# The order in which PSUM evictions walk their elements, in a DLRM tower with gathers and one-hot lookups

## The chip, the cores and the metric

One Trainium2 chip, of which one core runs the kernel. The metric is device time in microseconds, lower is better. Engines are called as in the profile: PE is TensorE, ACT is ScalarE, DVE is VectorE, POOL is GpSimd and SP is SyncE.

## The reference

A batch of 512 rows has 26 categorical features and one dense vector of 128 elements. Each feature is looked up in its table (125000, 12500, 1250 or 1000 rows of 128 float32). The 27 vectors of a row are multiplied with each other, the 351 products of different pairs and the dense vector go through three layers:

```python
combined = jnp.concatenate([sparse_x, dense_x[:, None, :]], axis=1)   # 512 x 27 x 128
interact = jnp.einsum('bfd,bgd->bfg', combined, combined)
z = interact[:, _TRIU_I, _TRIU_J]                                     # pairs f < g
h = jnp.concatenate([z, r_dense_x], axis=1)                           # 351 + 128
h = jnp.maximum(h @ W_top1 + b_top1, 0.0)                             # 512
h = jnp.maximum(h @ W_top2 + b_top2, 0.0)                             # 256
y = h @ W_top3                                                        # 1
```

## The kernel before

The batch is cut into four tiles of 128 rows. A vector of a feature is called a slot; there are 27, in the order: 19 gathered ones, 7 one-hot ones, the dense one. Everything ends in `combined_t`, an SBUF tensor with the 128 elements of a vector on the partitions and, along a partition, tile, k (32), j (4) and slot (32 places, 27 used), the slot innermost. Row j*32 + k of a tile is at [k, j]. So two neighbouring slots of a row are 4 bytes apart, two values of j 128 bytes, and two values of k 512 bytes.

**Gathered slots.** POOL issues 76 indirect DMAs (L355), one for each tile and slot, each of 128 table rows, in the order of the tiles. The slots are in six groups of 4, 4, 4, 4, 2 and 1. PE transposes a group into one of two PSUM banks (L610), and ACT evicts it into `combined_t` (L420). The gathers of tiles 2 and 3 reuse the room of tiles 0 and 1 and wait for their transposes.

**One-hot slots.** For the seven tables of 1000 rows the whole table is loaded; it is split into a rounded part and the rest (L368 on ACT, L469 on DVE), one-hot matrices are built (L485 on DVE, the last of a table by L380 and L385 on ACT), and PE multiplies them (L595, L597) into a bank of 512 columns, one for each row of the batch. ACT evicts it into the slot of all four tiles (L403), and puts the dense slot there from SBUF (L414).

**Dots.** A tile's products are made in four spans of two PSUM banks (`dot_span`, two of them in turn). A matmul (L631) takes four rows of the batch at once, 128 columns of `combined_t` against 4 x 26, and leaves on the diagonal blocks the 27 x 26 products of each row; eight matmuls fill a span. `move_dots` copies the diagonal blocks to `pairs` (27 used partitions in each of four quadrants, 7 chunks, 128 rows): for each j and each quadrant q one instruction of 27 partitions, with 8 rows times 7 columns (5 for the last quadrant). DVE copies j = 0 and 1 (L284), ACT j = 2 and 3 (L431), so each does eight copies a span. A span's PSUM is free once both have copied. `pairs` has the row of the batch innermost, so two columns of one row are 512 bytes apart there, and 8 rows are 32 adjacent bytes.

**Layers.** After a tile's spans ACT rounds `pairs` (L439, three parts) and DVE makes the rest (L507). PE does layer 1 as three products per chunk (L571, L572, L575), ACT the relu (L450, L455), PE turns the result (L659, L670), DVE copies it (L526, L543), PE does layer 2 (L678, L691), DVE the last dot product (L535, L537, L549). The last step turns `y` into four rows of 128 and stores them.

**Order.** `plan()` writes out one list of steps, and each engine does its own share of it in that order, joined by semaphores only. Transposes of the next tile lie between the spans and the parts of layer 1 of a tile. In the last tile the steps are: layer 1 of tile 2, with one group of transposes after each of its parts, the last two groups after the last part, `turn` of tile 2, the four spans of tile 3 with nothing between them, then the layers of tile 3.

Each eviction is one instruction whose output and input are walked in the same order of loops; that order is given by the `rearrange` of the two operands.

Of the kernel before, what the change touches and what calls it, by code (L numbers as in the profile page):

```python
# [24 lines left out]
B, D, P = 512, 128, 128  # L25
TILES = B // P
# [16 lines left out]
QUADS = P // QUAD  # L43
# [6 lines left out]
BANK_GROUPS = 4  # L50
SPAN_BANKS = 2
# [17 lines left out]
def quad_cols(q):  # L69
    return min(QCOLS, COLS - q * QCOLS)  # L70
# [75 lines left out]
def dlrm_kernel(nc, ids, hot_ids, dense_t, tables, w_pairs, w_dense, w2, b2, w3, out):  # L146
# [4 lines left out]
    with ExitStack() as ctx:  # L151
        def sb(name, shape, dt=f32):
            return ctx.enter_context(nc.sbuf_tensor(name, shape, dt))

        def pb(name, banks=1):
            return ctx.enter_context(nc.psum_tensor(name, [P, banks * BANK], f32))
# [20 lines left out]
        combined_t = sb("combined_t", [P, TILES, QUAD, QUADS, QUAD])  # L177
# [21 lines left out]
        slot_banks = [pb(f"slot_bank{i}") for i in range(2)]  # L199
# [38 lines left out]

        def hot_slot(i):

            return combined_t[:, :, :, :, i].rearrange("p t k j -> p t j k")

        def by_batch(ap):

            return ap.rearrange("p (t j k) -> p t j k", t=TILES, j=QUADS)


        def group_no(t, g):

            return t * n_groups + g  # L250
# [5 lines left out]
        def table_parts(i):  # L256
            half = CHUNKS[i] // 2 * D
            return [(0, half), (half, CHUNKS[i] * D)] if i == 0 else [(0, CHUNKS[i] * D)]
# [12 lines left out]
        def move_dots(copy, t, m, quads):  # L271


            span = dot_spans[(t * SPANS + m) % 2][:].rearrange("p (b n) -> p b n", b=SPAN_BANKS)
            for j in quads:
                for q in range(QUADS):
                    n = quad_cols(q)
                    at = q * QCOLS + j * COLS
                    src = span[j * QUAD:j * QUAD + SLOTS, :, 0:BANK_GROUPS * QUADS * COLS].rearrange(
                        "p b (k c) -> p b k c", k=BANK_GROUPS)[:, :, :, at:at + n]  # L280
                    k = j * QUAD + m * SPAN_ROWS
                    dst = pairs[q * QUAD:q * QUAD + SLOTS, 0:n, k:k + SPAN_ROWS].rearrange(
                        "p c (b k) -> p b k c", b=SPAN_BANKS)
                    last = copy(dst, src)  # L284
            return last

# [73 lines left out]
        @block.scalar  # L360
        def _(act):
            def split_table(i):

                act.wait_ge(table_in[i % TABLE_RING], 32 * (i // TABLE_RING + 1))
                if i >= TABLE_RING:
                    act.wait_ge(hot_used, hot_before[i - TABLE_RING + 1])
                for lo, hi in table_parts(i):
                    act.activation(table_hi[:, i % TABLE_RING, lo:hi], table_raw[:, i % TABLE_RING, lo:hi],  # L368
                                   ACT.Copy).then_inc(table_hi_done, 1)

            def last_one_hot(i):

                if i == 0:
                    act.wait_ge(last_rows_done, len(row_numbers))
                else:
                    act.wait_ge(last_hot_built, i)
                m = hot_before[i + 1] - 1
                w = sorted(row_numbers).index(CHUNKS[i])
                act.wait_ge(hot_ids_in[i % IDB_RING], 16 * (i // IDB_RING + 1))
                act.activation(distance[:], hot_ids_b[:, i % IDB_RING, :], ACT.Abs,  # L380
                               bias=last_rows[:, w:w + 1]).then_inc(distance_done, 1)
                if m >= HOT_RING:
                    act.wait_ge(hot_used, m - HOT_RING + 1)
                act.wait_ge(distance_done, i + 1)
                act.activation(one_hot[:, m % HOT_RING, :], distance[:], ACT.Relu,  # L385
                               bias=1.0, scale=-1.0).then_inc(last_hot_built, 1)

            act.wait_ge(rows_numbered, len(row_numbers))
            for n, c in enumerate(row_numbers):
                act.activation(last_rows[:, n:n + 1], row_numbers[c][:, c - 1:c], ACT.Copy,  # L390
                               scale=-1.0).then_inc(last_rows_done, 1)
            last_one_hot(0)
            for i in range(TABLE_RING):
                split_table(i)

            for step in STEPS:
                kind, i = step[0], step[1]
                if kind == "hot" and i >= 1:
                    last_one_hot(i)
                elif kind == "hot_slot":  # L400

                    act.wait_ge(hot_used, hot_before[i + 1])
                    act.activation(hot_slot(N_GATHERED + i),  # L403
                                   by_batch(hot_banks[i % 2][:]),
                                   ACT.Copy).then_inc(hot_slot_filled, 1)
                    if i + TABLE_RING < N_HOT:
                        split_table(i + TABLE_RING)
                elif kind == "x_hi":

                    act.wait_ge(x_in, 16)  # L410
                    act.activation(x_hi[:], x_t[:], ACT.Copy).then_inc(x_hi_done, 1)
                elif kind == "x_slot":

                    act.activation(hot_slot(SLOTS - 1), by_batch(x_t[:]), ACT.Copy).then_inc(x_slot_done, 1)  # L414
                elif kind == "transpose":

                    lo, hi = GROUPS[step[2]]
                    n, g = group_no(i, step[2]), hi - lo
                    act.wait_ge(transposed, n + 1)
                    act.activation(combined_t[:, i, :, :, lo:hi].rearrange("p k j g -> p g j k"),  # L420
                                   slot_banks[n % 2][:, 0:g * P].rearrange("p (g j k) -> p g j k", g=g, j=QUADS),
                                   ACT.Copy).then_inc(slots_filled, 1)
                elif kind == "dots":

                    m = step[2]
                    act.wait_ge(dot_span_full, i * SPANS + m + 1)
                    if m == 0 and i == 0:
                        act.wait_ge(pads_done, 3)
                    elif m == 0:
                        act.wait_ge(pairs_lo_done, PARTS * i)  # L430
                    move_dots(lambda d, a: act.activation(d, a, ACT.Copy), i, m, (2, 3)).then_inc(moved_act, 1)  # L431
                elif kind == "split":

                    act.wait_ge(moved_act, SPANS * (i + 1))
                    act.wait_ge(moved_dve, SPANS * (i + 1))
                    if i >= 2:
                        act.wait_ge(h1_full, i - 1)
                    for lo, hi in PAIR_PARTS:
                        act.activation(pairs_hi[:, i % 2, lo:hi, :], pairs[:, lo:hi, :],  # L439
                                       ACT.Copy).then_inc(pairs_hi_done, 1)  # L440
                elif kind == "weights_hi":

                    act.wait_ge(w1_in[i], 16)
                    act.activation(w1_hi[:, i, :], w1_raw[:, W_PLACES[i], :], ACT.Copy).then_inc(w1_hi_done, 1)
                elif kind == "layer1" and step[2] == len(L1_PARTS) - 1:

                    act.wait_ge(h1_full, i + 1)
                    if i >= 2:
                        act.wait_ge(h1t_full, i - 1)
                    act.activation(h1[:, i % 2, :], h_bank[:], ACT.Relu).then_inc(h1_done, 1)  # L450
                elif kind == "last_layer1":

                    act.wait_ge(h1_full, TILES + i)
                    act.wait_ge(h1t_full, TILES - 2)
                    act.activation(h1[:, (TILES - 1) % 2, i * HALF:(i + 1) * HALF], h_halves[i][:, 0:HALF],  # L455
                                   ACT.Relu).then_inc(h1_done, 1)

        @block.vector
        def _(dve):
# [14 lines left out]
            for step in STEPS:  # L474
# [19 lines left out]
                elif kind == "dots":  # L494
# [5 lines left out]
                    elif m == 0:  # L500
                        dve.wait_ge(pairs_lo_done, PARTS * i)
                    move_dots(dve.tensor_copy, i, m, (0, 1)).then_inc(moved_dve, 1)
                elif kind == "split":

# [236 lines left out]
```

## Time and profile before

| | |
|---|---|
| median of 3 runs | 138.16 us (137.9 to 138.63) |
| the profiled execution's own time | 137.04 us |
| its span, from the first instruction to the last | 135.2 us |
| busy: PE | 109.7 us, 81% |
| busy: ACT | 89.4 us, 66% |
| busy: POOL | 83.6 us, 62% |
| busy: DVE | 79.8 us, 59% |
| L420, evictions of transposes, 24 | 20.5 us |
| L431, pair copies on ACT, 128 | 32.7 us |
| L284, pair copies on DVE, 128 | 31.0 us |
| L403, evictions of hot slots, 7 | 4.3 + 3.4 us |
| mean granted clock of PE | 0.962 |

A row of the profile names the line, the engine and the operation, then output and input with partitions x elements; the means are of one instruction. The span lies inside the execution's own time, which is 1.8 us longer. Busy time is not the path: an engine can be busy beside another that is later.

### The profile page before, as it was taken

The numbers are of one execution on the slowest core, as the hardware profiler recorded it, in microseconds if no ns is written. First come the engines' busy times: TensorE is split into PE (matmuls) and PEld (weight loads), VectorE is DVE, ScalarE is ACT, GpSimd is POOL, SyncE is SP. The second block draws the span as 40 slices with busy tenths as digits, with TensorE's granted clock in tenths as the row PEclk, the third lists the DMA queues.
The fourth block names the chain that finished last, engine by engine and source line by source line (L and its number), as shares of the span: only waits on it lengthen the run. The fifth ranks groups of instructions, "written<-read, shape, count | busy, mean of one in ns | idle before, by whom it ended". The sixth has DMA issues, their size and how long they took to land.

```text
span 135.2 us, 1985 instructions
## 1 busy us (share of the span) xinstructions
PE 109.7 (81%) x641; PEld 92.4 (68%) x641; DVE 79.8 (59%) x227; ACT 89.4 (66%) x210; POOL 83.6 (62%) x83
## 2 busy tenths in 40 slices
PE   5908973969859498966299999879999999898992
PEld 5807751846738387955278989668997778787980
DVE  6066293897674895679830699600896603987222
ACT  4070336689786999999744699864899763997110
POOL 3787878888778889787878777777877810000000
PEclk9985699999999999999959999999999999999999
DMA  3797675667799247921212111211221200000000
GB/s 63 202 248 182 187 220 152 159 190 193 153 252 295 75 133 231 273 82 40 58 39 58 57 40 58 62 40 58 58 56 44 61 24 0 0 5 0 0 0 1
DMA packets 6694, 13.69 MB, mean 101 GB/s; under 512 B 1794, under 2 KB 2566, under 8 KB 6684
## 3 DMA queue, kind: packets, MB, share of 16 engines
q1 hardware_dynamic: 4252, 8.58, 23.3%
q0 software_dynamic: 2432, 4.99, 13.1%
q8 instruction: 5, 0.08, 0.3%
q14 instruction: 5, 0.04, 0.1%
HBM read 13.56 MB, written 0.00 MB: 100 GB/s over the span
## 4 chain that ended last, share of the span: by engine, by line
PE 48%; ACT 19%; DMA 14%; issue 9%; DVE 6%; SPq 2%; ACTq 0%
PE dot_span L631 15%; DMA arrivals<-tbl 14%; ACT pairs L431 10%; PE h_bank L571 5%; PE h_bank L575 5%; PE h_bank L572 5%; PE slot_bank L610 4%; DVE pairs L284 4%; ACT combined_t L420 4%; PE ht_bank L595 3%; PE ht_bank L597 3%; PE h_bank L595 2%; PE h_bank L597 2%; ACT one_hot L385 1%; DVE one_hot L485 1%
## 5 line engine op out<-in xcount | busy, mean ns | idle before, releaser
L355 POOL DMA_INDIRECT gathered<-tbl,idx x76 | 82.9, 1090 | 24.1 <-issue 22.2
L284 DVE COPY pairs<-dot_span 27x56 f32<-27x56 f32 (+1 forms) x128 | 31.0, 242 | 17.9 <-PE dot_span L631 16.0
L431 ACT ACTIVATE pairs<-dot_span 27x56 f32<-27x56 f32 (+1 forms) x128 | 32.7, 256 | 6.5 <-PE dot_span L631 4.8
L631 PE MATMUL dot_span<-combined_t 128*128 128x104 f32 x256 | 31.4, 276 | 3.0 <-DVE pairs L284 1.3
L631 PEld LDWEIGHTS dot_span<-combined_t 128*128 128x128 f32 x256 | 29.8, 192 | 5.0 <-DVE pairs L284 3.9
L420 ACT ACTIVATE combined_t<-slot_bank 128x512 f32<-128x512 f32 (+2 forms) x24 | 20.5, 899 | 5.4 <-PE slot_bank L610 5.3
L485 DVE TENSOR_SCALAR one_hot<-arrivals,row_numbers 125x512 fp32r<-125x512 int32 x49 | 20.1, 480 | 3.6 <-DMA arrivals<-hot_ids 3.6
L595 PE MATMUL h_bank<-one_hot,table_hi 125*128 125x512 f32 x32 | 14.8, 461 | 6.5 <-DVE table_lo L469 3.9
L469 DVE TENSOR_TENSOR table_lo<-arrivals,table_hi 125x1024 fp32r<-125x1024 f32 (+1 forms) x8 | 8.7, 1092 | 13.2 <-ACT table_hi L368 10.7
L571 PE MATMUL h_bank<-w_hi,pairs_hi 128*128 128x512 f32 (+1 forms) x28 | 11.5, 410 | 5.1 <-issue 3.7
L595 PE MATMUL ht_bank<-one_hot,table_hi 125*128 125x512 f32 x24 | 10.0, 415 | 5.6 <-ACT one_hot L385 4.8
L368 ACT ACTIVATE table_hi<-arrivals 125x1024 fp32r<-125x1024 f32 (+1 forms) x8 | 7.5, 953 | 10.4 <-DMA arrivals<-tbl 7.0
L597 PE MATMUL h_bank<-one_hot,table_lo 125*128 125x512 f32 x32 | 13.9, 436 | 0.0
L595 PEld LDWEIGHTS h_bank<-one_hot,table_hi 125*128 125x128 f32 x32 | 7.0, 218 | 9.1 <-DVE table_lo L469 4.1
L610 PE MATMUL slot_bank<-ident,gathered 128*128 128x128 f32 x76 | 11.7, 278 | 0.9 <-ACT combined_t L420 0.9
L610 PEld LDWEIGHTS slot_bank<-ident,gathered 128*128 128x128 f32 x76 | 9.6, 145 | 3.1 <-ACT combined_t L420 1.1
L575 PE MATMUL h_bank<-w_hi,pairs_lo 128*128 128x512 f32 (+1 forms) x28 | 11.1, 398 | 0.0
L572 PE MATMUL h_bank<-w_lo,pairs_hi 128*128 128x512 f32 (+1 forms) x28 | 10.7, 381 | 0.0
L571 PEld LDWEIGHTS h_bank<-w_hi,pairs_hi 128*128 128x128 f32 x28 | 5.6, 201 | 7.1 <-issue 5.8
L595 PEld LDWEIGHTS ht_bank<-one_hot,table_hi 125*128 125x128 f32 x24 | 4.5, 187 | 8.0 <-ACT one_hot L385 6.0
L597 PE MATMUL ht_bank<-one_hot,table_lo 125*128 125x512 f32 x24 | 9.4, 391 | 0.0
L380 ACT ACTIVATE distance<-arrivals,last_rows 125x512 f32<-125x512 int32 x7 | 4.9, 695 | 4.9 <-DMA arrivals<-hot_ids 4.9
(73 smaller groups left out, 119.9 us busy)
## 6 DMA issues: line engine op xcount, KB each, us to landing
arrivals<-tbl SPq DMA_DIRECT2D x7, 448.0 KB
arrivals<-w_pairs SPq DMA_DIRECT2D x7, 256.0 KB, 3.9
arrivals<-hot_ids SPq DMA_DIRECT2D x7, 250.0 KB
gathered<-tbl,idx POOLq DMA_INDIRECT x76, 2.8
w_sb<-w SPq DMA_DIRECT2D x1, 512.0 KB, 5.4
arrivals<-tbl SPq DMA_DIRECT2D x7, 52.0 KB
x_t<-dense_t SPq DMA_DIRECT2D x1, 256.0 KB, 11.9
arrivals<-w_dense SPq DMA_DIRECT2D x1, 256.0 KB, 8.8
```

The costliest lines, as they stand in the source:

```text
L284: last = copy(dst, src)
L355: pool.indirect_dma_start(gathered[:, t % GATHER_RING, n, :], None, tables[GATHERED[n]], bass.IndirectOffsetOnAxis(ap=idx[:, at:at + 1], a ...
L420: act.activation(combined_t[:, i, :, :, lo:hi].rearrange("p k j g -> p g j k"), slot_banks[n % 2][:, 0:g * P].rearrange("p (g j k) -> p g ...
L431: move_dots(lambda d, a: act.activation(d, a, ACT.Copy), i, m, (2, 3)).then_inc(moved_act, 1)
L485: dve.tensor_scalar(one_hot[:, n % HOT_RING, :], hot_ids_b[:, i % IDB_RING, :], row_numbers[CHUNKS[i]][:, c:c + 1], None, ALU.is_equal).th ...
L571: pe.matmul(to, hi, w1_hi[:, c, lo_col:hi_col], start=(n == 0), stop=False)
L572: pe.matmul(to, hi, w1_lo[:, c, lo_col:hi_col], start=False, stop=False)
L575: last = pe.matmul(to, lo, w1_hi[:, c, lo_col:hi_col], start=False, stop=(n == len(parts) - 1))
L595: pe.matmul(bank[:], table_hi[:, r, c * D:(c + 1) * D], one_hot[:, m % HOT_RING, :], start=(c == 0), stop=False)
L597: last = pe.matmul(bank[:], table_lo[:, r, c * D:(c + 1) * D], one_hot[:, m % HOT_RING, :], start=False, stop=(c == CHUNKS[i] - 1))
L610: last = pe.transpose(bank[:, m * P:(m + 1) * P], gathered[:, i % GATHER_RING, lo + m, :], ident[:])
L631: last = pe.matmul(dot_spans[n % 2][:, at:at + QUADS * COLS], combined_t[:, i, k].rearrange("p j s -> p (j s)"), combined_t[:, i, k, :, 1: ...
```

## The change

Four places get another order of loops. Which elements are copied, by which instruction and which engine, and all semaphores stay as they are.

- L420 walked slot, j, k (in one instruction, k innermost); it walks k, j, slot, the slot innermost. Written are then 4, 2 or 1 adjacent elements, and read are elements 512 bytes apart in PSUM (one transposed slot is 128 columns).
- `move_dots` walked bank, row of the bank, column; it walks column, bank, row. Written are then 8 adjacent elements, and read are elements one matmul apart (104 columns, 416 bytes) or one bank apart.
- `hot_slot` and `by_batch`, used by L403 and L414, walked tile, j, k; they walk tile, k, j. Written is one element in 32 as before, now in rising addresses of 128 bytes' step; read are elements 32 columns apart.

```diff
         def hot_slot(i):
-            return combined_t[:, :, :, :, i].rearrange("p t k j -> p t j k")
+            return combined_t[:, :, :, :, i]
 
         def by_batch(ap):
-            return ap.rearrange("p (t j k) -> p t j k", t=TILES, j=QUADS)
+            return ap.rearrange("p (t j k) -> p t k j", t=TILES, j=QUADS)
...
                     src = span[j * QUAD:j * QUAD + SLOTS, :, 0:BANK_GROUPS * QUADS * COLS].rearrange(
-                        "p b (k c) -> p b k c", k=BANK_GROUPS)[:, :, :, at:at + n]
+                        "p b (k c) -> p b k c", k=BANK_GROUPS)[:, :, :, at:at + n].rearrange("p b k c -> p c b k")
                     k = j * QUAD + m * SPAN_ROWS
                     dst = pairs[q * QUAD:q * QUAD + SLOTS, 0:n, k:k + SPAN_ROWS].rearrange(
-                        "p c (b k) -> p b k c", b=SPAN_BANKS)
+                        "p c (b k) -> p c b k", b=SPAN_BANKS)
...
-                    act.activation(combined_t[:, i, :, :, lo:hi].rearrange("p k j g -> p g j k"),
-                                   slot_banks[n % 2][:, 0:g * P].rearrange("p (g j k) -> p g j k", g=g, j=QUADS),
+                    act.activation(combined_t[:, i, :, :, lo:hi],
+                                   slot_banks[n % 2][:, 0:g * P].rearrange("p (g j k) -> p k j g", g=g, j=QUADS),
                                    ACT.Copy).then_inc(slots_filled, 1)
```

## Rows read from the trace of the kernel before

**Rows 1.** Windows by stage: length, PE, PEld, DVE, ACT, POOL busy, PE's clock, DMA

```profile
52.24:73.60 21.36, 16.21 (x100) 14.03 (x101) 12.23 (x40) 16.08 (x45) 16.48 (x17) 0.92 0.36 107
73.60:93.10 19.50, 17.98 (x122) 15.66 (x121) 10.62 (x39) 15.00 (x42) 14.90 (x16) 1.00 0.19 55
93.10:112.46 19.36, 18.30 (x125) 15.68 (x123) 10.66 (x40) 15.58 (x43) 11.82 (x12) 1.00 0.16 46
112.46:123.20 10.74, 9.92 (x75) 9.23 (x75) 8.47 (x33) 8.22 (x32) 0.00 (x0) 1.00 0.01 2
```

**Rows 2.** Page, part 4: the chain that ended last, by line

```profile
PE dot_span L631 15%; DMA arrivals<-tbl 14%; ACT pairs L431 10%; PE h_bank L571 5%; PE h_bank L575 5%; PE h_bank L572 5%; PE slot_bank L610 4%; DVE pairs L284 4%; ACT combined_t L420 4%; PE ht_bank L595 3%; PE ht_bank L597 3%; PE h_bank L595 2%; PE h_bank L597 2%; ACT one_hot L385 1%; DVE one_hot L485 1%
```

**Rows 3.** Timeline before the last dots; landing of POOL's last gather (107.4:109)

```profile
107.60 0.94 POOL L355 DMA_INDIRECT gathered<-tbl,idx  x1 [0.30 <-issue]
...
DMA to landing us min/median/max: 2.5/2.5/2.5
...
110.89 0.49 PE L610 MATMUL slot_bank<-ident,gathered 128*128 128x128 f32 x3
111.58 0.83 ACT L420 ACTIVATE combined_t<-slot_bank 128x256 f32<-128x256 f32 x2
...
111.97 0.43 ACT L420 ACTIVATE combined_t<-slot_bank 128x128 f32<-128x128 f32 x1
```

**Rows 4.** Timeline of the last tile's dots: start, length, engine, line, operation

```profile
112.46 3.82 PE L631 MATMUL dot_span<-combined_t 128*128 128x104 f32 x32
...
114.53 8.65 ACT L431 ACTIVATE pairs<-dot_span 27x56 f32<-27x56 f32 x32 [2.12 <-PE dot_span L631]
...
114.53 4.13 DVE L284 COPY pairs<-dot_span 27x56 f32<-27x56 f32 x16 [1.41 <-PE dot_span L631]
...
123.21 1.14 ACT L439 ACTIVATE pairs_hi<-pairs 128x128 fp32r<-128x128 f32 x3
```

**Rows 5.** ACT's groups by shape: count, then busy us, mean ns, idle before

```profile
L431 ACT ACTIVATE pairs<-dot_span 27x56 f32<-27x56 f32 x96 | 25.3, 264 | 6.1 <-PE dot_span L631 4.8
L420 ACT ACTIVATE combined_t<-slot_bank 128x512 f32<-128x512 f32 x16 | 17.1, 1081 | 3.6 <-PE slot_bank L610 3.4
L431 ACT ACTIVATE pairs<-dot_span 27x40 f32<-27x40 f32 x32 | 7.4, 231 | 0.4
...
L403 ACT ACTIVATE combined_t<-h_bank 128x512 f32<-128x512 f32 x4 | 4.3, 1084 | 2.2 <-PE h_bank L597 2.2
...
L420 ACT ACTIVATE combined_t<-slot_bank 128x256 f32<-128x256 f32 x4 | 2.6, 641 | 1.9 <-PE slot_bank L610 1.9
...
L450 ACT ACTIVATE h<-h_bank 128x512 f32<-128x512 f32 x3 | 1.8, 597 | 3.3 <-PE h_bank L575 3.3
...
L455 ACT ACTIVATE h<-h_bank 128x256 f32<-128x256 f32 x1 | 0.4, 383 | 2.3 <-PE h_bank L575 2.3
```

**Rows 6.** DVE's groups by shape, the same columns

```profile
L284 DVE COPY pairs<-dot_span 27x56 f32<-27x56 f32 x96 | 23.9, 249 | 17.5 <-PE dot_span L631 16.0
...
L284 DVE COPY pairs<-dot_span 27x40 f32<-27x40 f32 x32 | 7.1, 222 | 0.4
...
L526 DVE COPY h_t<-ht_bank 128x512 f32<-128x512 f32 x3 | 2.1, 691 | 5.1 <-PE ht_bank L659 5.0
...
L543 DVE COPY h_t<-slot_bank 128x256 f32<-128x256 f32 x1 | 0.4, 426 | 3.7 <-PE slot_bank L670 3.7
```

**Rows 7.** Timeline of tile 0, ACT's end of it

```profile
66.37 1.14 ACT L439 ACTIVATE pairs_hi<-pairs 128x128 fp32r<-128x128 f32 x3 [0.72 <-DVE pairs L284]
```

**Rows 8.** Timeline, two long gathers of POOL and DVE's work beside them

```profile
49.84 3.56 POOL L355 DMA_INDIRECT gathered<-tbl,idx  x1 [0.30 <-issue]
...
50.11 2.47 DVE L519 TENSOR_TENSOR w_lo<-arrivals,w_hi 128x512 fp32r<-128x512 f32 x4
...
105.86 1.44 POOL L355 DMA_INDIRECT gathered<-tbl,idx  x1 [0.30 <-issue]
...
104.96 1.52 DVE L507 TENSOR_TENSOR pairs_lo<-pairs,pairs_hi 128x128 fp32r<-128x128 f32 x3 [1.17 <-ACT pairs_hi L439]
```

## The prediction

> **What bounds the kernel now.** I read the stages first, then who is late in each. By stage [rows 1], TensorE is busy 16.2 of 21.4 us in tile 0 (from 52.24, behind the one-hot stage), 18.0 of 19.5 in tile 1, 18.3 of 19.4 in tile 2 and 9.9 of 10.7 while the last tile's dots run. After that about 12 us (135.2 - 123.2) are layer 1 and 2 of the last tile, where no changed line runs. So from 52.24 to 112.46 TensorE has 5.15 + 1.52 + 1.06 = 7.7 us of idle time that faster evictions could reach, and none could give more there. The chain that ended last [rows 2] puts 10% on the pair copies of ScalarE (L431), 4% on those of VectorE (L284) and 4% on L420: 13.5, 5.4 and 5.4 us of 135.2. All three are changed lines, so evictions are on the path and not only busy.
>
> The second thing to see is GpSimd. Its gathers run one behind the other, 0.94 us each and 0.30 between, and the last starts only at 107.60 and lands 2.5 us later, at 110.1 [rows 3]. TensorE transposes the last two groups from 110.89, ScalarE evicts them at 111.58, and the last tile's dots begin at 112.46 [rows 3, 4]. A tile can't start ahead of its last gather, and no changed instruction feeds GpSimd.
>
> **What an eviction costs, and what it would cost.** [rows 5] has each shape of ScalarE. Where the write is contiguous, 128x512 takes 597 ns and 128x256 takes 383: 0.84 ns an element and 169 fixed. L420 writes elements 512 bytes apart: 1081 and 641, so 1.72 ns an element. The difference is 0.88 ns for each element written alone. The pair copies also write 512 bytes apart: (264 - 169)/56 = 1.70 ns, the same rate. VectorE [rows 6]: contiguous 691 and 426, so 1.04 ns and 161 fixed; its pair copies run at (249 - 161)/56 = 1.57.
>
> The change turns the pair copies' writes into runs of 8 elements and L420's into runs of 4 (16 groups) or 2 (4 groups). The reads, contiguous or in runs of 7 now, become single elements 512 or 416 bytes apart in PSUM. No row shows a PSUM read of that kind. Its bounds are nothing on top of the contiguous rate, and the 0.88 ns (VectorE: 0.53) that the nearest rows show for single elements on the write side; above that lies the slower rival. I take nothing: the dearer rate has appeared here only on the write into SBUF, and the pair copies, which hop in PSUM after every 7 elements, show the same 1.70 as L420, which never hops there within a transpose [rows 5]. That speaks for PSUM not being the side that is paid for, though weakly.
>
> By that value the pair copies go from 264 to 169 + 56 x 0.84 = 216 on ScalarE and from 231 to 202; on VectorE from 249 to 219 and from 222 to 202. A span's eight copies with the gaps go from 8.65/4 = 2.16 us to 2.16 - 6 x 0.048 - 2 x 0.029 = 1.82 on ScalarE, and from 4.13/2 = 2.07 to 2.07 - 6 x 0.030 - 2 x 0.020 = 1.85 on VectorE [rows 4 to 6]. L420 goes from 1081 to 597 and from 641 to 383.
>
> The Trainium skill has a rule against this change: "Advanced Engine Details and Errata", section Memory Cachelines, says PSUM has lines of 8 bytes and that every two consecutive elements should be contiguous, as anything else slows matmuls significantly. The write rows above fit its SBUF half. If its PSUM half held for ScalarE and VectorE too, the reads would pay what the writes give back, and the time would be that of the no-change rival below.
>
> **Evictions that get no run.** The seven hot slots (L403), the dense slot (L414) and the four groups of one slot (L420, 0.43 us) write one element in 32 in either order. Their writes step 128 bytes instead of 512 in the inner loop, and their reads now step too. Bounds: nothing, or the 0.88 ns again, 0.45 us for 512 elements and 0.11 for 128; below nothing too, if a shorter step is cheaper, which no row shows. I take nothing. In the one-hot stage most of these lie beside TensorE and the table loads; the last hot slot is awaited by the first dots, so at most 0.45 us shows there, and what follows covers it. The last group of one slot is on the path (111.97 in [rows 3]).
>
> **Where it goes, up to the last tile.** Of the chain's terms the pair copies would shrink by 0.34/2.16 = 16% on ScalarE (2.1 us) and 0.22/2.07 = 11% on VectorE (0.6), and L420 by 45% (2.4): 5.1 us, about 4 of it ahead of 112.46. Tile 0 alone shows how it comes: between 52.24 and 66.37 ScalarE does four spans of copies and a group of 512 [rows 1, 7], 4 x 0.34 + 0.48 = 1.8 us. But what is late next is the last gather. With TensorE ready early, the one-slot group is transposed at 110.1, reaches ScalarE at about 110.4 (three transposes took 0.49, one is taken at 0.3 [rows 3]), is evicted in 0.43, and the dots start at 110.9 instead of 112.46. The gain is cut to **1.55 us**, whatever the 4 us were. The gathers' own train may move by half a microsecond: the one at 49.84 took 3.56 us, as long as VectorE's w_lo work from 50.11 to 52.58 lasted, and that at 105.86 took 1.44 beside pairs_lo from 104.96 [rows 8]. When VectorE's work moves, other gathers are caught. The Trainium skill ("SBUF — State Buffer", section SBUF: two separate sides) says that VectorE with two SBUF inputs and GpSimd take one port pair in turn, which fits these rows.
>
> **The last tile.** From 112.46 ScalarE's 32 copies are back to back for 8.65 us from 114.53 [rows 4]; pairs_hi starts 10.75 us after the first dots. TensorE gives a span every 1.83 us (two in 3.82, of which 0.15 is the last one's tail), and a span is ready 2.05 after its start. With copies of 1.85: copies of span 0 end at 3.91; span 2 starts at 3.97; span 3, which needs TensorE and the copies of span 1, at 5.82 and is ready at 7.87; its copies end at 9.72 and pairs_hi starts at 9.74. The gain is **1.0 us**, and TensorE and the copies are then even. Beyond it the tail is as it was.
>
> Sum: 1.55 + 1.0 = 2.55 us off the span of 135.2, so 132.65; the profiled execution's 137.04 becomes 134.5. The median of the runs is 138.16, 1.1 above the profiled one, and the forecast is made against it: **135.6**. Its own range: the gather train by 0.5 either way, and 0.6 to 1.2 in the last tile, gives 134.8 to 136.4.
>
> **Rivals.** *Half paid.* A read of single elements costs half of what the write did: 241 and 234 ns for the large pair copies, 822 for L420. The 4 us ahead of the last tile become 2, the last gather still cuts them to 1.5 or less, and the last tile gives 0.5: 136.3 to 136.9. *No change.* The reads cost 0.88 ns (0.53): the durations of L420, L431 and L284 stay, or something else than the run length made them long, so that the change doesn't do what it says. The hot slots then may pay on both sides; only the last one and the last one-slot group show, 0.45 + 0.11: 138.2 to 138.7. *Slower.* A single-element read from PSUM costs more than the single-element write; that is the point from which it turns. At twice the price, L431 takes 313 ns and L420 1531: the chain's terms grow by 18% of 13.5, 12% of 5.4 and 42% of 5.4, together 5.4 us: 143.6. What speaks against it is only that the pair copies' hops in PSUM don't show.
>
> **Chances.** Forecast 0.60, half paid 0.15, no change 0.14, slower 0.11. A difference under 0.5% (0.7 us) is about what a measurement of this kernel can't tell from no change. Faster 0.75, same 0.14, slower 0.11. The range takes in the first three cases, 134.8 to 138.6; it leaves out the slower rival and a little below.
>
> **What the profile after would show.** L420 on 128x512 near 600 ns and L431 on 27x56 near 216 if the reads are free; 1081 and 264 again if they pay. The gathers' last start near 107.6, and the last transposes waiting for it, which they don't now. The 32 copies of the last tile no longer back to back on ScalarE. I am wrong if the reads pay, if the gathers end over a microsecond elsewhere, or if TensorE, and not the last gather, still sets the start of the last dots.

## The result and the profile after

| | before | after |
|---|---|---|
| median of the runs taken side by side (4 and 4) | 138.31 us | 132.36 us |
| ratio, 95% interval | | 0.957 (0.952 to 0.963) |
| profiled execution's own time | 137.04 us | 131.97 us |
| its span | 135.2 us | 130.2 us |

The forecast was 135.6 with a range of 134.8 to 138.6. The kernel became faster, as forecast, but by 5.9 us where 2.6 were forecast, and the time lies 2.4 us under the range. The profiled executions are 5.07 us apart. A second comparison on another chip, told below, gave a ratio of 0.965 (0.958 to 0.972), so some 5 us is the better figure for the change itself. Some executions of most kernels here are 1.5% or more longer than its fastest; the ratios leave them out, the medians and spreads hold them.

The evictions came first in the forecast, so they are read first. These are the groups by shape of ScalarE and then of VectorE in the changed kernel (count, then busy us, mean ns, idle before); they answer to [rows 5] and [rows 6].

```profile
L431 ACT ACTIVATE pairs<-dot_span 27x56 f32<-27x56 f32 x96 | 20.2, 211 | 8.3 <-PE dot_span L631 7.0
L420 ACT ACTIVATE combined_t<-slot_bank 128x512 f32<-128x512 f32 x16 | 9.4, 594 | 6.0 <-PE slot_bank L610 5.8
...
L431 ACT ACTIVATE pairs<-dot_span 27x40 f32<-27x40 f32 x32 | 6.3, 196 | 0.4
...
L403 ACT ACTIVATE combined_t<-h_bank 128x512 f32<-128x512 f32 x4 | 4.5, 1116 | 4.1 <-PE h_bank L597 3.8 <-issue 0.3
...
L450 ACT ACTIVATE h<-h_bank 128x512 f32<-128x512 f32 x3 | 1.8, 598 | 4.6 <-PE h_bank L575 4.6
L420 ACT ACTIVATE combined_t<-slot_bank 128x256 f32<-128x256 f32 x4 | 1.6, 406 | 1.7 <-PE slot_bank L610 1.7
...
L420 ACT ACTIVATE combined_t<-slot_bank 128x128 f32<-128x128 f32 x4 | 1.6, 393 | 0.9 <-PE slot_bank L610 0.8
```

```profile
L284 DVE COPY pairs<-dot_span 27x56 f32<-27x56 f32 x96 | 19.8, 206 | 19.7 <-PE dot_span L631 18.3
...
L284 DVE COPY pairs<-dot_span 27x40 f32<-27x40 f32 x32 | 6.2, 194 | 0.4
```

L420 now takes 594 ns for 512 elements, the same as the relu L450 (598), which reads and writes contiguously. So reading single elements from PSUM costs nothing here, and the runs of 4 give back the whole 0.88 ns an element. The pair copies are at 211 and 206 ns, a little under the 216 and 219 of the forecast. The one-slot group of L420, which writes single elements in either order, went from 431 ns to 393.

Next, the start of the last tile's dots, to be laid beside [rows 3] and [rows 4]. The rows are from the timeline of the changed kernel (start, length, engine, line, operation, and in brackets the idle time before it with what ended it).

```profile
105.15 0.94 POOL L355 DMA_INDIRECT gathered<-tbl,idx  x1 [0.30 <-PE slot_bank L610]
...
106.48 0.41 PE L610 MATMUL slot_bank<-ident,gathered 128*128 128x128 f32 x2 [0.24 <-DMA gathered<-tbl,idx]
...
107.77 0.30 PE L610 MATMUL slot_bank<-ident,gathered 128*128 128x128 f32 x1 [0.88 <-DMA gathered<-tbl,idx]
...
108.11 0.39 ACT L420 ACTIVATE combined_t<-slot_bank 128x128 f32<-128x128 f32 x1 [0.80 <-PE slot_bank L610]
...
108.55 7.74 PE L631 MATMUL dot_span<-combined_t 128*128 128x104 f32 x64
...
110.62 3.53 ACT L431 ACTIVATE pairs<-dot_span 27x56 f32<-27x56 f32 x16 [2.12 <-PE dot_span L631]
110.62 3.51 DVE L284 COPY pairs<-dot_span 27x56 f32<-27x56 f32 x16 [1.37 <-PE dot_span L631]
...
118.14 1.14 ACT L439 ACTIVATE pairs_hi<-pairs 128x128 fp32r<-128x128 f32 x3
```

The last tile went as worked out: the dots follow the landing of the last gather through one transpose and one eviction, TensorE runs its 64 matmuls without a break, and pairs_hi starts 9.59 us after the first dots (forecast 9.74, before 10.75). But the dots start at 108.55 and not at 110.9, because the last gather starts at 105.15, where [rows 3] has 107.60. TensorE waits for it, 0.24 and 0.88 us, which it didn't before. That is the forecast's cap, only set earlier. The experiments ask why it moved.

### The profile page after: what moved, and what is told of

Read it like the earlier page. It is cut to its first block, busy times and chain, and to the rows that moved or that the text cites. A ratio compares the mean times of both kernels' runs of the same rounds, so it can differ in the third digit from the quotient of the medians.

```text
span 130.2 us, 1985 instructions
## 1 busy us (share of the span) xinstructions
PE 108.9 (84%) x641; PEld 92.6 (71%) x641; DVE 75.0 (58%) x227; ACT 76.4 (59%) x210; POOL 81.2 (62%) x83
## 4 chain that ended last, share of the span: by engine, by line
PE 56%; DMA 23%; ACT 7%; issue 5%; DVE 5%; SPq 2%; ACTq 0%
DMA arrivals<-tbl 21%; PE dot_span L631 20%; PE slot_bank L610 5%; PE h_bank L571 5%; PE h_bank L575 5%; PE h_bank L572 5%; PE ht_bank L678 3%; PE h_bank L595 2%; PE h_bank L597 2%; DVE pairs L284 2%; DMA gathered<-tbl,idx 2%; ACT pairs L431 2%; PE ht_bank L595 2%; PE ht_bank L597 1%; ACT combined_t L420 1%
## 5 line engine op out<-in xcount | busy, mean ns | idle before, releaser
L355 POOL DMA_INDIRECT gathered<-tbl,idx x76 | 80.4, 1058 | 24.1 <-issue 21.9
L284 DVE COPY pairs<-dot_span 27x56 f32<-27x56 f32 (+1 forms) x128 | 26.0, 203 | 20.1 <-PE dot_span L631 18.3
L631 PE MATMUL dot_span<-combined_t 128*128 128x104 f32 x256 | 30.5, 275 | 1.4 <-DVE pairs L284 1.0
L431 ACT ACTIVATE pairs<-dot_span 27x56 f32<-27x56 f32 (+1 forms) x128 | 26.5, 207 | 8.6 <-PE dot_span L631 7.0
L595 PE MATMUL h_bank<-one_hot,table_hi 125*128 125x512 f32 x32 | 15.5, 485 | 5.6 <-DVE table_lo L469 4.1
L420 ACT ACTIVATE combined_t<-slot_bank 128x512 f32<-128x512 f32 (+2 forms) x24 | 12.3, 529 | 8.6 <-PE slot_bank L610 8.3
L597 PE MATMUL h_bank<-one_hot,table_lo 125*128 125x512 f32 x32 | 14.7, 459 | 0.0
L597 PEld LDWEIGHTS h_bank<-one_hot,table_lo 125*128 125x128 f32 x32 | 7.5, 233 | 1.6
```

What stands on the lines that cost most here:

```text
L355: pool.indirect_dma_start(gathered[:, t % GATHER_RING, n, :], None, tables[GATHERED[n]], bass.IndirectOffsetOnAxis(ap=idx[:, at:at + 1], a ...
L420: act.activation(combined_t[:, i, :, :, lo:hi], slot_banks[n % 2][:, 0:g * P].rearrange("p (g j k) -> p k j g", g=g, j=QUADS), ACT.Copy).t ...
L595: pe.matmul(bank[:], table_hi[:, r, c * D:(c + 1) * D], one_hot[:, m % HOT_RING, :], start=(c == 0), stop=False)
L597: last = pe.matmul(bank[:], table_lo[:, r, c * D:(c + 1) * D], one_hot[:, m % HOT_RING, :], start=False, stop=(c == CHUNKS[i] - 1))
L631: last = pe.matmul(dot_spans[n % 2][:, at:at + QUADS * COLS], combined_t[:, i, k].rearrange("p j s -> p (j s)"), combined_t[:, i, k, :, 1: ...
```

## The experiments

Two theories. **Chance of the train**: the last gather decides in the changed kernel, but where the gather train ends varies between executions of any kernel, and the forecast took one execution's end for the kernel's. **Own pace**: the gathers don't decide, and the time follows the evictions and TensorE alone. A third, which I held first, is between them: the train ends earlier because the change moves VectorE's work. A gather is called caught where its issue takes longer than 0.94 us beside VectorE's work with two inputs from SBUF. Each kernel differs from one of the two by the edit shown.

### The kernel before, once more

No edit.

> The kernel before, unchanged, profiled once more. The theory (call it the last gather): the start of the last tile's dots is set by the landing of GpSimd's last gather, and the 2.45 us by which that gather started earlier after the change come from fewer gathers caught behind VectorE's two-input work. The rival (chance): the end of the gather train varies by a microsecond or two between executions of one kernel, as the first table's landing did (14.95 and 14.11 us, ahead of any changed instruction), and the change has nothing to do with it. Last gather: the last gather starts at 107.6 within 0.6. Chance: it starts anywhere from 105 to 109. Time 138.3 either way.

Measured: ratio 1.003 (0.993 to 1.012), median 137.17 us; the kernel before beside it ran from 135.14 to 139.57 in 25 runs. GpSimd's last gather and the last tile in this execution:

```profile
105.56 0.95 POOL L355 DMA_INDIRECT gathered<-tbl,idx  x1 [0.30 <-issue]
...
110.65 0.49 PE L610 MATMUL slot_bank<-ident,gathered 128*128 128x128 f32 x3
...
112.22 3.82 PE L631 MATMUL dot_span<-combined_t 128*128 128x104 f32 x32
...
122.96 1.14 ACT L439 ACTIVATE pairs_hi<-pairs 128x128 fp32r<-128x128 f32 x3
```

The train ends 2.0 us earlier than in the first profile of the same kernel, and the rest hardly moves: the dots start at 112.22 instead of 112.46 and pairs_hi at 122.96 instead of 123.21. So the train's end is not fixed by the kernel, and "fewer gathers caught because of the change" can't be the whole reason for the 2.45 us.

It is a part of it, though. Behind the one-hot stage the first profile of the kernel before has these caught gathers in tile 0, and the changed kernel one:

```profile
57.44 1.20 POOL L355 DMA_INDIRECT gathered<-tbl,idx  x1 [0.30 <-issue]
...
63.94 1.12 POOL L355 DMA_INDIRECT gathered<-tbl,idx  x1 [0.30 <-issue]
...
67.87 1.18 POOL L355 DMA_INDIRECT gathered<-tbl,idx  x1 [0.30 <-issue]
69.35 1.25 POOL L355 DMA_INDIRECT gathered<-tbl,idx  x1 [0.30 <-issue]
```

```profile
60.04 1.11 POOL L355 DMA_INDIRECT gathered<-tbl,idx  x1 [0.30 <-issue]
```

The second profile of the kernel before has four there too (1.13 to 1.23 us), and so have three of the runs below that keep the old order in L420 and the pair copies; the second one of the changed kernel has one (1.08). These are 0.8 us that recur with the change. The 2.45 us are then 1.16 by which the gather beside w_lo starts earlier (48.68 against 49.84), 0.8 of tile 0, and 0.5 of the gather at 105.86, which took 1.44 us and has no like in this execution. Of the 1.16 us, 0.8 come from one gather in the one-hot stage that took 2.09 us instead of 1.29, and such gathers differ between executions of the kernel before as well.

With this execution's train the cap would have been 105.56 + 2.5 + 0.3 + 0.43 + 0.1 = 108.9, against 112.22: 3.3 us and not 1.55.

### One part at a time

Only L420 (the hunk at L420 of the change, alone):

> Only the evictions of transposes (L420) take the new order. L420 near 594 and 406 ns, pair copies as before (264 and 249). Last gather: the dots of the last tile start about 0.9 us after the last gather lands, the last tile is as before (10.7 us from its first dots to pairs_hi), time 136.3 with a train that ends as before and less by what the train gives. Rival (the evictions' own sum: the gathers never decide): 2.4 us less, 135.9, with the transposes of the last slot not waiting for a gather.

Measured: ratio 0.982 (0.972 to 0.992), median 135.49 us beside 137.77. L420 595 and 408 ns, pair copies 264 and 248. The last transpose waits for its gather:

```profile
108.39 0.30 PE L610 MATMUL slot_bank<-ident,gathered 128*128 128x128 f32 x1 [0.88 <-DMA gathered<-tbl,idx]
...
109.17 1.03 PE L631 MATMUL dot_span<-combined_t 128*128 128x104 f32 x7
```

Only the pair copies (the hunk in `move_dots`, alone):

> Only the pair copies (L284, L431) take the new order: 206 and 211 ns as in the changed kernel, L420 1081. Last gather: the last tile gives 1.16 us by itself, and ahead of it the cap of the last gather: 1.3 plus what the train moves, time 135.0 to 136.0. Evictions' own sum: 2.7 us, plus the larger saving than forecast (53 and 43 ns in place of 48 and 30): 3.2 us in all, 135.1. The two differ in the last transposes: waiting for a gather by the first, for ScalarE by the second.

Measured: ratio 0.971 (0.954 to 0.989), median 132.68 us, faster than either theory expected (135.0 to 136.0). The copies are at 211 and 206 ns, L420 at 1075, and here too the last transpose waits for a gather, 0.21 us. The last tile takes 9.58 us from its dots at 109.37 to pairs_hi at 118.95, as in the changed kernel, so that stage is the pair copies' alone.

Only the hot slots and the dense slot (the hunks in `hot_slot` and `by_batch`):

> Only the hot slots and the dense slot (L403, L414) take the new order, which gives them no run: 1100 to 1125 ns against 1084 and 1119, 1181 against 1128. Both theories: within 0.3 us of the kernel before, 138.0 to 138.6. If the steps on both sides added up, 1.5 us for each L403 and up to 0.5 us more time.

Measured: ratio 0.996 (0.989 to 1.003). L403 takes 1113 and 1107 ns, L414 1174. The evictions that gain no run lose at most 0.05 us each and nothing that shows in the time.

The two useful parts give 1.8% and 2.9%, and together 3.5 to 4.3%. By the intervals the whole change can't be told from the pair copies alone. The starts of pairs_hi in each profile say where, without the noise of the one-hot stage, in us from one tile's to the next (my differences); the last column is from the first dots of tile 0 to the last tile's pairs_hi:

| kernel | tile 0 to 1 | 1 to 2 | 2 to 3 | first to last | with tile 0 |
|---|---|---|---|---|---|
| before | 18.88 | 19.37 | 18.59 | 56.84 | 70.97 |
| before, again | 18.91 | 19.39 | 18.57 | 56.87 | 70.99 |
| before, without the last tile's gathers | 18.76 | 19.38 | 18.61 | 56.75 | 70.88 |
| only L420 | 18.24 | 18.51 | 19.64 | 56.39 | 70.17 |
| only pair copies | 17.75 | 18.22 | 17.37 | 53.34 | 66.11 |
| after | 17.37 | 17.58 | 18.53 | 53.48 | 65.86 |
| after, again | 17.31 | 17.60 | 17.77 | 52.68 | 65.06 |
| after, without the last tile's gathers | 17.33 | 17.57 | 17.47 | 52.37 | 64.74 |

Only L420 gains 1.5 us over two tiles and loses 1.05 of it again in the third, where it waits for the gathers; its dots had started 2.5 us earlier than in the kernel before (49.76), so the train was late beside them. The changed kernel gains 3.3 over two tiles and next to nothing in the third. The kernel with the pair copies alone is 1.0 us behind the changed one over two tiles and 1.16 ahead of it in the third. That is how a cap by something independent looks. It also means that the gains of the two parts don't add up: in the first profile of the changed kernel the part in L420 brings 0.25 us more than the pair copies alone, and in the second 1.05.

### Without the last tile's gathers

Both kernels, with the gathers of tile 3 left out; its transposes read tile 1's rows again:

```diff
-            for t in range(TILES):
+            for t in range(TILES - 1):
                 for g, (lo, hi) in enumerate(GROUPS):
...
-                    pe.wait_ge(rows_in[i % GATHER_RING][step[2]], 16 * (hi - lo) * (i // GATHER_RING + 1))
+                    pe.wait_ge(rows_in[i % GATHER_RING][step[2]],
+                               16 * (hi - lo) * ((i if i < TILES - 1 else 1) // GATHER_RING + 1))
```

> The kernel before without the 19 gathers of the last tile (it transposes the rows of tile 1 once more, so the last tile's results are those of other rows). Last gather: in the kernel before no transpose waits for a gather, so nothing is gained but what the gathers cost others: 138.0 to 138.4. Rival (evictions' own sum, the gathers never decide): the same. It is the other half of the pair that decides.

> The changed kernel without the 19 gathers of the last tile. Last gather: TensorE's waits of 0.24 and 0.88 us before the last transposes go, and with them the wait of ScalarE for the last group: 1.1 to 1.3 us less than the changed kernel, 131.1 to 131.3, and the distance to the kernel before without these gathers grows from 5.9 to about 7.1. Evictions' own sum: no change, 132.3.

Measured: 0.993 (0.987 to 0.999) for the kernel before, median 137.30 us, and 0.946 (0.933 to 0.958) for the changed one, median 130.33. They are 7.0 us apart, as the last gather had it. From the first pairs_hi to the last the kernel before takes 56.75 us, as with the gathers (56.84 and 56.87), and the changed one 52.37, 1.1 less than with them (53.48). The 1.1 us are as long as the two waits of 0.24 and 0.88. So in the changed kernel the gathers cost that much in its first profile, 0.3 in its second, and in the kernel before nothing that these stretches show. Own pace by itself gains 4.4 us here, and 6.1 with tile 0.

### A longer train

Two more gathers, into a tile that nobody reads, ahead of the last tile's 19 (the spare tile, its semaphore and SyncE's wait for it ahead of the store of the result are not shown):

```diff
+                if t == TILES - 1:
+                    for n in range(2):
+                        at = t * FEATURES + GATHERED[n]
+                        pool.indirect_dma_start(
+                            spare[:, n, :], None, tables[GATHERED[n]],
+                            bass.IndirectOffsetOnAxis(ap=idx[:, at:at + 1], axis=0)
+                        ).then_inc(spare_in, 16)
```

> The changed kernel once more, as the mark for the three beside it. Theory (the last gather decides in the changed kernel, and where the gather train ends varies from one execution to the next by up to 2.6 us, whatever the kernel): the last gather starts between 105 and 108, the last one-slot transpose waits for its landing, and the last dots start 3.3 to 3.5 us after that gather's start, as in the first profile (105.15 to 108.55). Rival (TensorE's and the evictions' own pace decides, and the wait in the first profile was an accident): no wait, and the last dots start at a fixed distance of about 55.3 us behind the first ones. Time 132.4 either way.

> The changed kernel with two more gathers ahead of the last tile's (into a tile that nobody reads), 2.5 us of GpSimd. Last gather decides: the last dots start 2.5 us later, time 134.9, and TensorE waits over 3 us ahead of the last transposes. Own pace decides: 132.4 to 133.3 (it has about 1.1 us of room).

> The kernel before with the same two gathers. In its second profile the last gather started at 105.56 and landed at 108.1, 2.5 us ahead of the transposes at 110.65; in the first at 107.60, 0.8 us ahead. Last gather varying from execution to execution: 0 to 1.7 us more by execution, median about 0.5 more, 138.3, with or without a wait of up to 1.7 us in the profile. Rival (my forecast's reading, a train that always ends near 107.6): 1.7 us more in every execution, 139.5.

Measured beside each other on one chip (the kernel before: median 136.70 us): the changed kernel again 132.12 us, ratio 0.965 (0.958 to 0.972); with two more gathers 134.78 us, ratio 0.988 (0.983 to 0.994); the kernel before with two more 137.38 us, ratio 1.005 (1.001 to 1.009). The same 2.5 us of GpSimd cost 2.7 us in the changed kernel by the medians (3.1 by the ratios) and 0.7 in the kernel before. The profiles show where, first the changed kernel with two more, then the kernel before with two more:

```profile
109.61 0.95 POOL L365 DMA_INDIRECT gathered<-tbl,idx  x1 [0.30 <-PE slot_bank L620]
...
108.52 1.09 PE L620 MATMUL slot_bank<-ident,gathered 128*128 128x128 f32 x4 [2.94 <-DMA gathered<-tbl,idx]
...
113.77 1.43 PE L641 MATMUL dot_span<-combined_t 128*128 128x104 f32 x8
```

```profile
108.31 1.14 POOL L365 DMA_INDIRECT gathered<-tbl,idx  x1 [0.30 <-issue]
...
113.03 0.49 PE L620 MATMUL slot_bank<-ident,gathered 128*128 128x128 f32 x3
```

TensorE waits 2.94 us for a gather in the first and not at all in the second, whose last gather landed 3.9 us after its start, at 112.2, 0.8 us ahead of the transposes. With the pair without the last tile's gathers this settles which kernel the gathers bind.

Sizes can't be read from these two executions: they took 137.52 and 139.21 us, where the medians are 134.78 and 137.38. In the first the long wait cost more than itself. TensorE had been busy 0.58 of the 3 us up to 108, and then its granted clock was 0.50, the lower of its two levels (1.2 GHz):

```profile
105.00:108.00 3.00, 0.58 (x3) 0.15 (x1) 0.00 (x0) 0.00 (x0) 2.39 (x3) 0.96 0.26 66
108.00:110.00 2.00, 1.48 (x6) 1.41 (x7) 0.00 (x0) 0.35 (x1) 1.39 (x3) 0.50 0.12 33
```

Four transposes took 1.09 us there and 0.60 at the full clock, and the last dots started 4.16 us after the last gather's start instead of 3.40.

The 0.7 us of the kernel before suggest that its train is not at its late end in most executions, or two more gathers would have cost 1.7 us in every one. The second profile of the changed kernel doesn't decide between the theories: its last gather starts at 104.72, a little ahead of the expected 105 to 108, the wait is 0.19 us, and the last dots start 3.48 us after that gather and 55.47 after the first dots, which is what both theories had. The pace and the train are nearly even there, and which one decides depends on the execution.

### What holds a gather up

VectorE's w_lo as a memset in place of the difference of two SBUF operands, which leaves out the low part of the first layer's weights:

```diff
-                    dve.tensor_tensor(w1_lo[:, i, :], w1_raw[:, W_PLACES[i], :], w1_hi[:, i, :].bitcast(f32),
-                                      ALU.subtract).then_inc(w1_lo_done, 1)
+                    dve.memset(w1_lo[:, i, :].bitcast(f32), 0.0).then_inc(w1_lo_done, 1)
```

> The changed kernel with each w_lo (VectorE, two inputs from SBUF) replaced by a memset of the same output, so the low part of the first layer's weights is left out. By the last gather, w_lo holds up the gather at 48.68 by 2.6 us and one later by 0.2: that gather takes 0.94 to 1.6 us, the train ends 2 to 2.8 us earlier, and the last dots start earlier by what TensorE and the evictions then allow (its waits for the gather are 1.1 us): 1.0 to 1.5 us less, 130.9 to 131.4. Rival (the gather is held up by something else, such as the bytes on the DMA queues at that time): it still takes 3.5 us and the time stays at 132.3, less at most 0.5 for VectorE's shorter work in tile 0.

> The kernel before with the same replacement. Last gather: the gather at 49.84 takes 0.94 to 1.6 us and the train ends 2 to 3 us earlier, but the last transposes did not wait for a gather in this kernel, so the time falls only by what VectorE's shorter work in tile 0 gives: 137.6 to 138.3. Rival (the train sets the time of the kernel before as well): 2 us or more less, 136.

Measured: ratio 0.950 (0.939 to 0.961) for the changed kernel, median 130.95 us; the kernel before with the same edit 137.81 us beside 137.80. The gather that meets this work took 3.57 us in the changed kernel, and 1.16 with the memset. First the rows of the changed kernel, then those with the memset:

```profile
48.68 3.57 POOL L355 DMA_INDIRECT gathered<-tbl,idx  x1 [0.30 <-issue]
...
48.96 2.47 DVE L519 TENSOR_TENSOR w_lo<-arrivals,w_hi 128x512 fp32r<-128x512 f32 x4
```

```profile
48.33 1.16 POOL L355 DMA_INDIRECT gathered<-tbl,idx  x1 [0.30 <-issue]
...
48.73 2.11 DVE L519 MEMSET w_lo<- 128x512 f32 x4
```

The memset takes nearly as long and doesn't hold the gather up (1.16 us in the kernel before with it, too), so VectorE being busy or writing is not what does; its reading from SBUF is, here of two inputs. Beside VectorE's copies from PSUM (L284) the gathers take 0.94 us; work with a single input from SBUF was not tried by itself. From the 29th gather to the last the train takes 59.5 us with the memset (45.50 to 105.04) and 62.1 without (43.01 to 105.15). That the profiled train ended no earlier is again the one-hot stage: its 29th gather was 2.5 us later, and TensorE still waits 1.06 and 0.30 us for gathers. Whether the shorter hold gains time is therefore not shown: the interval of 0.950 overlaps those of the changed kernel (0.957 and 0.965). For the kernel before four executions show no gain in the median, which fits a kernel that the train doesn't bind, but is weak by itself.

Then the same thing as a change for use, with the memsets of `pairs` between the four early w_lo (the memsets are split to fit and their waiters wait for five, not shown):

```diff
-    steps.extend([("pads", 0), ("x_lo", 0)])
-    steps.extend(("weights_lo", c) for c in W_ORDER[:W_EARLY])
+    steps.append(("x_lo", 0))
+    for n, c in enumerate(W_ORDER[:W_EARLY]):
+        steps.extend([("pads", n), ("weights_lo", c)])
```

> The changed kernel with VectorE's memsets of pairs put between the four early w_lo, in place of ahead of them, so that the two-input instructions are no longer back to back for 3.1 us. Theory (a gather is held up until VectorE's two-input work ends or leaves a gap): the 3.57 us gather becomes one or two of 1.3 to 2, the train ends 1 to 2 us earlier, and the time falls by up to the 1.1 us that TensorE waits: 131.3 to 132.0. Rival (a gap of 0.3 us is too short, or the memsets hold it up too): no change, 132.4.

Measured: 132.66 us, ratio 0.973 (0.968 to 0.978), beside 0.965 (0.958 to 0.972) for the changed kernel: not faster. The gathers there, and the last w_lo:

```profile
47.85 1.39 POOL L356 DMA_INDIRECT gathered<-tbl,idx  x1 [0.30 <-issue]
49.55 2.96 POOL L356 DMA_INDIRECT gathered<-tbl,idx  x1 [0.30 <-issue]
...
51.08 0.62 DVE L522 TENSOR_TENSOR w_lo<-arrivals,w_hi 128x512 fp32r<-128x512 f32 x1
```

The gather at 49.55 still lasts until 52.51, after the last w_lo (51.08 + 0.62). Gaps of 0.27 us don't let it through. Whether longer ones would was not tried.

## Why the prediction was right or wrong

**What bounds the kernel: right.** The changed lines were on the path and GpSimd's train was next late. In the changed kernel the last transposes wait for a gather; a longer train lengthens it by some 3 us, and the kernel before by 0.7.

**The price of an eviction: right.** 594 ns for 597, 211 for 216, 196 for 202; VectorE's 206 and 194 were set at 219 and 202, and the two-slot group's 406 at 383. VectorE's saving was mis-sized, 43 ns a copy where 30 stood; a fixed part read from copies of 128 partitions didn't carry over to its copies of 27. The upper bound, 0.88 ns on the reads, didn't come; the half-paid, no-change and slower rivals all needed it and fell together.

**Reads from PSUM and the rule against the change.** ScalarE's and VectorE's reads cost nothing more at 416 or 512 bytes' step (594 ns against 598 for 512; 211 against the 216 worked out for 416), and the writes lost their cost with runs of 4, and all but 23 ns of it with runs of 2. The PSUM half of the Trainium skill's rule ("Advanced Engine Details and Errata", section Memory Cachelines), which is told of matmuls, doesn't hold for these two engines here; its SBUF half, two or more accesses to a line of 16 bytes, fits.

**The evictions without a run: right** that they don't show. L403 went from 1084 and 1119 to 1116 and 1123, so steps on both sides didn't add up. The one-slot group of L420, taken as unchanged, fell by 38 ns.

**Ahead of the last tile: here it failed.** The step was "The gain is cut to 1.55 us, whatever the 4 us were". The mechanism held in kind, and the prediction had named this as a sign of being wrong ("if the gathers end over a microsecond elsewhere"); the size came from the last gather's start at 107.60, one number of one execution. With as many gathers it was 105.56 in the kernel before itself, 108.17 with only the hot slots changed, and 105.15 and 104.72 in the two profiles of the changed kernel. So the cap is loose by some 2 us from one execution to another, and 0.8 us of its move come with the change. The dots moved by 112.46 - 108.55 = 3.91 us. I had allowed half a microsecond for the train, from two long gathers; [rows 8] should have told that a catch there is worth 0.5 to 2.6 us over the usual 0.94. And it hangs on little: in the two profiles of the kernel before, the gather beside w_lo starts within 0.22 us of the same time but is the 33rd in one and the 34th in the other, which is a whole gather of 1.25 us.

**The uncapped gain** was low too. I had worked out about 4 us ahead of 112.46. Without the last tile's gathers the stretch from the first dots to the last tile's goes from 60.11 us to 55.17, so 4.9. That the 4 us agree with the 3.91 is luck: too low a gain, of which the gathers took back 1.1. The shares of the chain were no good guide either. With tile 0, in the table's last column, the pair copies alone gain 4.9 us, last tile included, where the chain's terms gave them 2.7. Why they bring more than their own shortening stays open.

**The last tile: right**, 1.16 for 1.0 us. The copies take 1.76 us a span in place of 1.82 and 1.85, so they wait 0.39 us for TensorE before the third span, and TensorE never waits for them: its 64 matmuls end 7.74 us after their start, where 7.87 stood.

**The sum** is then 3.91 + 1.16 = 5.07 us where 1.55 + 1.0 = 2.55 stood; the profiled executions differ by 5.07. The rest up to the 5.95 of the medians is spread: the second comparison gives 3.5%, 4.8 us. The range missed because its lower end rested on the same cap. (The forecast's own range adds up to 134.9 to 136.5 by its terms and not 134.8 to 136.4, which changes nothing.)

## What to carry to other kernels

Where an eviction from PSUM reorders its elements, walk them so that the writes into SBUF come in runs of two or more and let the reads hop: price both orders from two rows of the trace, one contiguous and one not. And before a gain is cut at a cap that something independent sets, ask how firm that cap's time is: take it from more than one execution, or put its possible shift into the range. Once such a gain is had, the independent train is the next thing to look at, as 2.5 us more of it cost some 3 here; but all of the last tile's gathers together cost no more than 1.1 us, and neither try to shorten the train was shown to gain.

## What was not expected of the hardware

ScalarE's and VectorE's reads of single float32 elements 416 and 512 bytes apart in PSUM ran at the contiguous rate (594 ns against 598 for 512 elements), while single writes into SBUF cost 0.88 ns more an element at 512 bytes' step and about the same at 128 bytes' (1084 and 1116 ns). A gather's issue takes 3.57 us instead of 0.94 beside VectorE's work with two SBUF inputs, and 1.16 beside memsets of the same output. And executions of one kernel differ more than a profile lets one guess: the first dots started at 52.24 and 51.97 in two profiles of the kernel before and at 49.76 with only L420 changed, and its runs spread from 135.14 to 139.57 us on one chip. What sets the length of the one-hot stage, and so the train's phase against VectorE's work, was not tried and stays open.
